# Weights-times-values on quarters of the array, unrolled loops and a precomputed constant row in a two-layer cross-attention kernel

## The edit

1. Each 128x128x128 values product (two records) becomes four 64x64x64 products, one for each sequence (rows of the array) and each half of the head's features (columns). `PRT` loses its zeros. The products of the first sequences go to one PSUM bank, those of the second to the other, and both are complete only at the end of all eight.
2. `CHI` and `CLO` no longer add the extra value's vector. They are made by sequence instead of by head, with strided access.
3. GpSimd multiplies the output weights by that vector, two rows of 128x256 for each pair of heads, and sums them in `acc`. One matmul of ones by `acc` for each layer, in the slot before the last group's, sums over the partitions; VectorE adds the output bias and GpSimd adds the row to `x` instead of the bias alone, three slots later than before.
4. All hardware loops of the units, the last attention and the MLPs become straight-line code.
5. The copy of the extra key into `KT` is done once in four slots.

```diff
             DV = [sb(f"DV{a}", [P, 2 * K], scope=ph) for a in range(2)]
             BO = sb("BO", [P, NL, D], scope=ph)
-            BOL = sb("BOL", [P, D], scope=ph)
+            ROW = sb("ROW", [P, D], scope=ph)
+            ones = sb("ones", [P, P], scope=ph)
+            acc = [sb(f"acc{L}", [P, D], scope=ph) for L in range(NL)]
+            tmp = sb("tmp", [P, 2, D], scope=ph)
             QT = sb("QT", [P, 2, GTOK], scope=ph)
             KT = sb("KT", [P, 2, GTOK // S, KEYS], scope=ph)
             V = [sb(f"V{a}", [P, GT, 256], scope=ph) for a in range(2)]
@@ -204,17 +207,25 @@
             sm = sb("sm", [P, 2 * GT], scope=ph)
             ri = sb("ri", [P, 2 * GT], scope=ph)
             PR = sb("PR", [P, 2 * GT, S], scope=ph)
-            PRT = sb("PRT", [P, 2 * GT, P], scope=ph)
+            PRT = sb("PRT", [P, 2 * GT, S], scope=ph)
             CHI = sb("CHI", [P, 2, GTOK], F32R, scope=ph)
             CLO = sb("CLO", [P, 2, GTOK], F32R, scope=ph)
             SCALE = float(K) ** -0.5
+
+            def by_tile(b):
+                return bank[3 + b][:, :].rearrange("p (t q) -> p t q", q=S)
+
+            def of_batch(t, b):
+                return t[:, :, :].rearrange("p h (t b q) -> p (h t) b q", b=2, q=S)[:, :, b, :]
+
...
+            ident_one, ident_done, ones_set = sem("ident_one"), sem("ident_done"), sem("ones_set")
+            row_mul, row_acc, row_set = sem("row_mul"), sem("row_acc"), sem("row_set")
             bo_in = sem("bo_in")
...
@@ -240,7 +251,7 @@
 
 
                 slot(L, L * UNITS, 0, L * HP, None, False)
-                with e.Fori(0, UNITS // OLD - 1) as i:
+                for i in range(0, UNITS // OLD - 1):
                     for u in range(OLD):
                         slot(L, L * UNITS + i * OLD + u + 1, u + 1, L * HP + i * 2 + (u + 1) // G, i * 2 + u // G, False)
                 i = UNITS // OLD - 1
...
@@ -281,7 +292,16 @@
                     e.wait_ge(ident_one, 1)
                     e.affine_select(out=ident[:, :], in_=one, compare_op=ALU.is_equal, fill=0.0, base=0,
                                     pattern=[[-1, P]], channel_multiplier=1).then_inc(ident_done, 1)
-                    e.memset(PRT[:, :, :], 0.0).then_inc(prt_zero, 1)
+                    e.memset(ones[:, :], 1.0).then_inc(ones_set, 1)
+                    for m in range(NL):
+                        e.memset(acc[m][:, :], 0.0).then_inc(row_acc, 1)
+
+                    def row(m):
+                        for h in range(2):
+                            e.wait_ge(row_mul, 2 * m + h + 1)
+                            e.wait_ge(row_acc, NL + 2 * m + h)
+                            e.tensor_tensor(acc[m // HP][:, :], acc[m // HP][:, :], tmp[:, h, :],
+                                            ALU.add).then_inc(row_acc, 1)
 
                     def split(m, a):
 
@@ -291,7 +311,15 @@
                                                 WHI[a][:, j, :, :].bitcast(F32), ALU.subtract)
                         e.wait_ge(w_in[a], 16 * (m - a) + 32)
                         e.tensor_tensor(DV[a][:, :], VROW[a][:, 0, :], VROW[a][:, 1, :], ALU.subtract)
-                        e.tensor_copy(PB[a][:, :, :], PH[:, :, bass.ds(2 * m, 2)]).then_inc(w_split, 1)
+                        if m < NL * HP:
+
+                            e.wait_ge(row_acc, NL + 2 * m)
+                            for h in range(2):
+                                e.tensor_scalar(tmp[:, h, :], W[a][:, 3, h, :], PH[:, 4, 2 * m + h:2 * m + h + 1], None,
+                                                ALU.mult).then_inc(row_mul, 1)
+                        e.tensor_copy(PB[a][:, :, :], PH[:, :, slice(2 * m, 2 * m + 2)]).then_inc(w_split, 1)
+                        if m < NL * HP:
+                            row(m)
 
                     def slot(L, n, at, pair, hp, last):
                         g, a = at % G, (at // G) % 2
@@ -307,21 +335,18 @@
                                 split(pair + 1, 1 - a)
                         if norm_now is not None:
                             norm_lo(e, norm, *norm_now)
-                        if at == 0:
-                            e.tensor_copy(BOL[:, :].unsqueeze(1), BO[:, bass.ds(L, 1), :]).then_inc(bo_set, 1)
-                        if last and 1 <= at <= G:
-
-                            e.wait_ge(bo_set, L + 1)
-                            e.wait_ge(x_settled, 2 * n + 2)
-                            xs = X[:, (at - 1) * GT:at * GT, :]
-                            e.tensor_tensor(xs, xs, BOL[:, :].unsqueeze(1).to_broadcast([P, GT, D]),
+                        if last and at >= G and front:
+
+                            e.wait_ge(row_set, L + 1)
+                            e.wait_ge(x_settled, 2 * n)
+                            xs = X[:, (at - G) * GT:(at - G + 1) * GT, :]
+                            e.tensor_tensor(xs, xs, ROW[:, :].unsqueeze(1).to_broadcast([P, GT, D]),
                                             ALU.add).then_inc(bo_added, 1)
 
                     split(0, 0)
                     for g in range(G - 1):
                         norm_lo(e, norm, 0, g)
-                    e.wait_ge(bo_in, 16)
-                    with e.Fori(0, NL) as L:
+                    for L in range(0, NL):
                         slots(e, L, slot)
 
                 @block.tensor
...
@@ -371,12 +396,16 @@
                             e.wait_ge(v_shift, 2 * n)
                             e.wait_ge(pt_out, n)
                             e.wait_ge(x_settled, 2 * n)
-                            for h in range(2):
-                                for p in range(GT):
-                                    i = e.matmul(bank[3 + h][:, p * P:(p + 1) * P],
-                                                 V[(at - 1) % 2][:, p, h * K:(h + 1) * K],
-                                                 PRT[:, h * GT + p, :], start=True, stop=True)
-                                i.then_inc(c_done, 1)
+                            for j in range(2 * GT):
+                                h, p = j // GT, j % GT
+                                for dims in (slice(0, S), slice(S, P)):
+                                    for b in range(2):
+                                        keys = slice(b * S, (b + 1) * S)
+                                        i = e.matmul(bank[3 + b][dims, j * S:(j + 1) * S],
+                                                     V[(at - 1) % 2][keys, p, h * K + dims.start:h * K + dims.stop],
+                                                     PRT[keys, j, :], start=True, stop=True)
+                                        if j == 2 * GT - 1 and dims.start:
+                                            i.then_inc(c_done, 1)
                         if front:
                             values(1)
                         if at == 0:
@@ -387,9 +416,17 @@
 
                             e.wait_ge(q_out, 2 * n + 2)
                             e.wait_ge(k_out, 2 * n + 2)
-                            e.wait_ge(kb_set, n + 1)
+                            if g == 0:
+                                e.wait_ge(kb_set, pair + 1)
                             if back:
                                 e.wait_ge(sub_done, n)
+                            if last and at == G - 1:
+
+                                e.wait_ge(ones_set, 1)
+                                e.wait_ge(row_acc, NL + 2 * HP * (L + 1))
+                                for c in range(DC):
+                                    e.matmul(logits[:, c, 384:512], ones[:, :], acc[L][:, c * P:(c + 1) * P],
+                                             start=True, stop=True)
                             for h in range(2):
                                 for q in range(GTOK // S):
                                     p, b = q // 2, q % 2
...
@@ -471,10 +508,9 @@
                         if bridge and norm_now is not None and front:
                             norm_sqrt(e, norm, *norm_now)
                         if back:
-                            for h in range(2):
-                                e.wait_ge(c_done, 2 * n - 1 + h)
-                                e.activation(CHI[:, h, :], bank[3 + h][:, :], ACT.Identity,
-                                             bias=PB[ab][:, 4, h:h + 1]).then_inc(c_hi, 1)
+                            for b in range(2):
+                                e.wait_ge(c_done, 2 * n - 1 + b)
+                                e.activation(of_batch(CHI, b), by_tile(b), ACT.Copy).then_inc(c_hi, 1)
                         if norm_now is not None and not front:
                             norm_sqrt(e, norm, *norm_now)
...
@@ -524,8 +560,8 @@
                         if front:
                             if g == 0:
                                 e.wait_ge(w_split, pair + 1)
-                            e.tensor_copy(KT[:, :, :, S], PB[a][:, 2, :].unsqueeze(2).to_broadcast([P, 2, GTOK // S])
-                                          ).then_inc(kb_set, 1)
```

(47 more changed lines are left out.)

## The computation

```python
def _cross_attention(q_in, kv_in, wq, bq, wk, bk, wv, bv, wo, bo, bias_k, bias_v):
    qh = (q_in @ wq + bq).reshape(b, q_len, H, K)
    kh = (kv_in @ wk + bk).reshape(b, t, H, K)
    vh = (kv_in @ wv + bv).reshape(b, t, H, K)
    kh = jnp.concatenate([kh, jnp.broadcast_to(bias_k, (b, 1, H, K))], axis=1)
    vh = jnp.concatenate([vh, jnp.broadcast_to(bias_v, (b, 1, H, K))], axis=1)
    logits = jnp.einsum('bqhk,bthk->bhqt', qh, kh) / scale
    weights = jax.nn.softmax(logits, axis=-1)
    ctx = jnp.einsum('bhqt,bthk->bqhk', weights, vh).reshape(b, q_len, H * K)
    return ctx @ wo + bo
x = x + _cross_attention(_layer_norm(x, ln1_scale, ln1_offset), xf_1, ...)   # twice
...
```

## The kernel as it stood

| | |
|---|---|
| timed runs | 1470.0, 1472.1, 1473.35 us; median 1472.1 us |
| profiled execution | 1473.54 us, span 1471.5 us |
| mean granted TensorE clock | 0.972 of full speed |
| instructions | 29136 |
| TensorE matmul (PE) busy | 1382.8 us, 94%, 11347 records |
| TensorE weight load (PEld) busy | 1244.3 us, 85% |
| VectorE (DVE) busy | 927.7 us, 63% |
| ScalarE (ACT) busy | 633.3 us, 43% |
| GpSimd (POOL) busy | 537.8 us, 37% |
| CHI made by ScalarE | 688 ns each, 128 of them |
| CLO made by VectorE | 750 ns each, 128 of them |

### Its profile

One profiled execution on the slowest core, in us unless ns is written; L12 is line 12 of the kernel. 1 busy time (PEld: TensorE's weight loads), 2 busy tenths in 40 slices (PEclk: granted clock), 3 DMA queues, 4 the chain that ended last, 5 costly groups with the idle time before them and its releaser, 6 DMA issues. The chain is left out here.

```text
span 1471.5 us, 29136 instructions
## 1 busy us (share of the span) xinstructions
PE 1382.8 (94%) x11347; PEld 1244.3 (85%) x11347; DVE 927.7 (63%) x1838; ACT 633.3 (43%) x1045; POOL 537.8 (37%) x457
## 2 busy tenths in 40 slices
PE   4999999999999889999999999996998999997898
PEld 3899889898988779988998989886887888886787
DVE  6567666667677856666666666786423477776322
ACT  4534343444443653434343434354323246665521
POOL 3413223133144323313323134342852045555654
PEclk8999999999999989999999999997999999999899
DMA  7101011010010101101011011000000000001000
GB/s 231 32 7 37 2 37 37 2 37 25 13 37 1 37 2 37 37 2 37 1 37 38 1 37 37 2 1 26 1 0 8 1 1 0 0 0 62 4 29 29
DMA packets 31725, 35.37 MB, mean 24 GB/s; under 512 B 955, under 2 KB 29187, under 8 KB 31619
## 3 DMA queue, kind: packets, MB, share of 16 engines
q1 hardware_dynamic: 31394, 33.70, 7.1%
q10 hardware_dynamic: 226, 0.10, 0.0%
HBM read 31.70 MB, written 2.10 MB: 23 GB/s over the span
## 5 line engine op out<-in xcount | busy, mean ns | idle before, releaser
L304 POOL TENSOR_TENSOR V<-V,DV 128x512 f32<-128x512 f32 x128 | 165.1, 1289 | 609.9 <-ACT V L463 609.9
L168 PE MATMUL bank<-SRC_HI,WHI 128*128 128x512 f32 (+1 forms) x576 | 231.8, 402 | 12.9 <-issue 8.6
L169 PE MATMUL bank<-SRC_LO,WHI 128*128 128x512 f32 (+1 forms) x576 | 230.7, 401 | 0.0
L170 PE MATMUL bank<-SRC_HI,WLO 128*128 128x512 f32 (+1 forms) x576 | 230.2, 400 | 0.0
L542 DVE STREAM_TRANSPOSE PRT<-PR 32x256 f32<-32x256 f32 x512 | 223.3, 436 | 8.3
L560 DVE SCALAR_TENSOR_TENSOR CLO<-bank,PB,CHI 128x512 fp32r<-128x512 f32 x128 | 95.7, 750 | 147.4 <-ACT CHI L476 139.1
L455 ACT ACTIVATE QT<-bank,PB 128x512 f32<-128x512 f32 x128 | 87.9, 689 | 190.6 <-PE bank L170 190.6
L168 PE MATMUL bank<-WHI,CHI 128*128 128x256 f32 x512 | 152.4, 298 | 3.1 <-DVE CLO L560 3.1
L168 PE MATMUL bank<-WHI,SRC_HI 128*128 128x256 f32 x512 | 149.4, 292 | 0.0
L376 PE MATMUL bank<-PRT,V 128*128 128x128 f32 x1024 | 130.2, 281 | 20.5 <-DVE PRT L542 12.0
L170 PE MATMUL bank<-WHI,CLO 128*128 128x256 f32 x512 | 145.6, 284 | 0.0
(11 more groups left out here) (165 smaller groups left out, 3052.0 us busy)
## 6 DMA issues: line engine op xcount, KB each, us to landing
W<-in_wall SPq DMA_DIRECT2D x18, 1024.0 KB, 5.5
VROW<-in_vrow SPq DMA_DIRECT2D x18, 256.0 KB, 5.7
V<-in_ctx SPq DMA_DIRECT2D x4, 512.0 KB, 5.6
X<-in_x SPq DMA_DIRECT2D x4, 512.0 KB, 6.7
mlp_w<-in_w SPq DMA_DIRECT2D x2, 1024.0 KB, 8.9
out<-X SPq DMA_DIRECT2D x4, 512.0 KB, 2.9
BO<-in_borow SPq DMA_DIRECT2D x1, 256.0 KB, 7.0
W<-in_qw SPq DMA_DIRECT2D x1, 256.0 KB, 3.9
```

The lines of the kernel that those rows point to most:

```text
L168: e.matmul(dst, a_hi, b_hi, start=start, stop=False, **kw)
L169: e.matmul(dst, a_hi, b_lo, start=False, stop=False, **kw)
L170: return e.matmul(dst, a_lo, b_hi, start=False, stop=stop, **kw)
L304: e.tensor_tensor(vs, vs, DV[a][:, :].unsqueeze(1).to_broadcast([P, 2, 2 * K]), ALU.add).then_inc(v_shift, 1)
```

## Measured

Faster: a run takes 3.7% less time than it did.

The changed kernel takes 1416.29 us (median of 4 runs, 1415.35 to 1419.67) beside 1471.05 us for the kernel before on the same chip: a ratio of 0.963, 95% interval 0.961 to 0.965, 55 us less.

The account below looks back on a forecast made before the run. The prediction took TensorE, busy 94% of the span, to bound the kernel: 1472 us, less 31 for quarters and 10 for loops, plus 5 for later CHI and 1 for matmuls with ones, gives 1437 us, range 1408 to 1492.

Parts of the forecast that it names:

- the loops: Hardware loops written out: should return most of 8.6 and 4.4 us of issue and queue waits, about 10 us in all.
- the give-back: Two CHI, the second CLO and handovers, 2.3 us, must fit under 2.7 us of other work; 5 us added as tight.
- TensorE bounds the slots: In the 64 slots TensorE is busy 94% of the span, so a shorter TensorE stream shortens the kernel.
- Four quarters overlap twice as well as two halves: Values product: 64 records at about 18 ns, stage 1.3 us with shape changes, 0.48 us less per slot, 31 us in all.
- the weight load or the issue sets their pace: Half-array products cost 36 ns a record at 65 columns and 40 ns at 17, so streamed columns do not set the pace.
- The strongest way to the other side: Values product: quarters at 36 ns a record, 43 us more, less 10 for loops, about 1505 us; slower overall given 0.19.
- GpSimd's extra work lies off the path: GpSimd's added work for the extra value's vector was claimed to add nothing to the kernel's time.
- the matmuls with ones: The two matmuls of ones that sum GpSimd's rows were claimed to cost 1 us.

## Looking back

### Why the prediction was right, and where its sum was not

The forecast was 1437 us, between 1408 and 1492, and faster at 0.77; it came out at 1416.3 us. The direction and the main mechanism were right; the loops and the give-back for the later CHI were mis-sized. The main cause is the overlap of quarter-array products on TensorE: with the values product alone put back on the full array (and CHI and CLO by head, as it asks), the changed kernel took 1452.1 instead of 1416.3 us, 36 of the 55 us gained. The rest is the hardware loops: with them alone written out, the kernel before took 1451.9 us instead of 1472.5, 21 us less.

1. *TensorE bounds the slots, so what shortens its stream comes off the end.* Right. The values stage, from the last three-pass group ahead of the values product to the first behind it, is 0.52 us shorter in most of the 64 slots (2.06 and then 1.54 us), at least 33 us in all, and putting the product back costs 34 to 36 us. Nothing of it was lost to another engine.

2. *Four quarters overlap twice as well as two halves: 18 ns a record, 31 us off.* Right, with 17.0 ns and 33 us. That it is overlap was shown by the order: with all products of one quarter in a row a record took 52 ns and the kernel 1559 us. The forecast read this from two rows before the change, products on half the array that cost 36 ns with 65 streamed columns and 40 ns with 17. Its reading, "the weight load or the issue sets their pace", can now be narrowed. Issue does not, since 64 records pass at 17.0 ns. The width of the weight fits: in the values, logits and 17-column products of these traces a part of the array takes a new record every 58 ns where the weight has 64 columns, with 17, 64 or 65 streamed columns and with one, two or four parts at work in turn, and every 112 ns where it has 128 columns, with 64 or 128 streamed. So row halves with 128-column weights took 60 ns a record in spite of their overlap, and the kernel with them 1471.5 us.

3. *The strongest way to the other side, quarters that issue no faster than halves, about 1505 us.* It did not happen: 17.0 ns were measured, and the pace would have had to be 36 ns. (Its sum leaves out the 5 and 1 us that the forecast's own sum adds; with them it is 1511 us.)

4. *Dropping the loops returns most of 8.6 us of issue and 4.4 us of queue waits and a little later, 10 us.* This is the term that was most mis-sized: with the loops alone written out the kernel before became 20.6 us faster by medians, 22.0 us by spans. The forecast took the idle time before the first Q record for the cost of a loop. But the 4.4 us stayed (4.3 us in both kernels without loops): they are one wait at the turn from the attention layers to the first MLP. And a loop end can cost more than its idle time: behind the first jump back of the loop over units the granted clock was 0.51 for 3.4 us, so that slot was 18.1 instead of 14.4 us, with only 1.98 us idle. The four jumps back of the two layers cost 11.3 us, the turn between the layers 3.7 us, and the stages behind the attention layers up to 7 us more; there two traces of kernels without loops differ by 5 us among themselves.

5. *Both CHI now start after the last product; 5 us are given back.* Wrong. TensorE's wait for CLO went from 3.1 to 4.0 us only, and all of it is two waits of 2.0 us, in the last slot of each layer, where no projections and logits cover the chain. The forecast added two CHI of 0.69 us, a CLO of 0.75 us and handovers to 2.3 us, against 2.7 us of cover; by these numbers nothing had to be given back. In the slot at 223 us these are the rows of ScalarE and VectorE:

```profile
224.17 1.09 ACT L513 ACTIVATE CHI<-bank 128x512 fp32r<-128x512 f32 x2 [0.51 <-PE bank L404]
...
224.80 1.29 DVE L596 TENSOR_TENSOR CLO<-bank,CHI 128x512 fp32r<-128x512 f32 x2 [1.63 <-ACT CHI L513]
```

One CHI takes 0.60 us instead of 0.69, as it does on the full array too once the extra value's vector is left out, the two 1.09 us together, and both CLO are done at 226.09, 2.04 us after TensorE left the product at 224.05. The output product, for which they are made, began at 226.76.

6. *GpSimd's extra work lies off the path, and the matmuls with ones cost 1 us.* Right in sum, wrong in one place. All of the row's parts and the single key copy moved the median by 0.2 us between two kernels without loops that differ in them and in CHI's and CLO's added vector alone, and the slot with the ones takes 14.4 instead of 13.9 us in each layer, 1 us in all. Underneath, two effects cancel in the first layer. With the row added three slots later, three slots late in the layer take 43.6 us instead of 45.3, since the values stage there is no longer 2.8 but 2.1 us; and the first slot in which the next layer norm runs takes 17.3 us instead of 15.7. There GpSimd's work was on the path. In the changed kernel its row add comes just ahead, and its V adds then fall on VectorE's `XN`, which takes 2.79 us; TensorE waits 2.2 us for it:

```profile
460.29 2.38 POOL L343 TENSOR_TENSOR X<-X,ROW 128x1024 f32<-128x1024 f32 x1
...
462.64 1.26 POOL L332 TENSOR_TENSOR V<-V,DV 128x512 f32<-128x512 f32 x1
...
463.18 2.79 DVE L128 TENSOR_SCALAR XN<-X,mv,rs 128x256 f32<-128x256 f32 x4
...
464.47 1.35 POOL L332 TENSOR_TENSOR V<-V,DV 128x512 f32<-128x512 f32 x1 [0.57 <-ACT V L500]
...
466.02 1.09 PE L137 MATMUL bank<-ident,XN 128*128 128x128 f32 x8 [2.20 <-DVE XN L128]
```

With only the loops written out, the same `XN` runs between two V adds of GpSimd and takes 1.38 us:

```profile
479.64 1.26 POOL L304 TENSOR_TENSOR V<-V,DV 128x512 f32<-128x512 f32 x1 [3.57 <-ACT V L463]
...
481.60 1.38 DVE L128 TENSOR_SCALAR XN<-X,mv,rs 128x256 f32<-128x256 f32 x4
...
483.23 1.27 POOL L304 TENSOR_TENSOR V<-V,DV 128x512 f32<-128x512 f32 x1 [2.33 <-ACT V L463]
```

That GpSimd's company is what slows `XN` is read from these two rows; no run moved the row add alone.

The terms were off by 2 to 5 us for the quarters, by 10 to 12 us for the loops, by 4 us for the give-back, and by about 1 us for the row, all in the same direction; together that is 17 to 22 us, beside the 21 us between forecast and result.

### What to carry to other kernels

A float32 product with 64 contracted rows and 64 output features is worth putting on quarters of the array if neighbours in the program are on different quarters: 17 ns a record against 52 ns in the other order, and 36 us of 1452 us against one zero-padded product on the full array. Splitting only the rows was worse than not splitting (1471.5 against 1452.1 us): the weight kept its 128 columns, and each half took a record only every 112 ns, as the full array does. A hardware loop in a stream that TensorE fills should be priced by the distance between the same instruction in neighbouring iterations, not by the idle time at its end, since the clock can fall behind that gap (18.1 us against 14.4 us, with 1.98 us idle).

### What the runs showed that was not expected

In the kernel before, a standstill of TensorE of 1.98 us was followed by 3.4 us at a granted clock of 0.51 of full speed, so that a 2 us gap cost 3.7 us; the gap at the same place of the second layer, 1.82 us, was followed by the same. The gaps at the second jump back, 1.71 and 1.74 us, were followed by no fall, but neither was the longer one of 2.20 us in the changed kernel, behind which the clock stayed at 1.00. The length of the gap alone did not decide.

Half the array by rows (60 ns a record, 1.93 us for the stage's product) was slower than the full array with half of its inputs zeros (1.71 us for 16 records, 107 ns each).

Straight-line code of 33171 instructions, 4035 more than before, did not starve TensorE: the instruction queue moved 1.87 MB instead of 1.43, and of new gaps only 0.7 us of "issue" shows, before an output product at about 596 us.
